# Layer 0 in chunk pairs, denominators of two head pairs at once, expert bias on GpSimd, short arm first

## The diff under test

The list for layer 0 is written out anew: the chunks of scores and of value products go two by two, a pair's first two value products follow its last scores, its last two follow the next pair's first scores, and the other work of neighbouring batches is called at five places per pair, "a" to "e". `z0` is called once for two pairs, with 32 columns per head in place of 64; the copies, transpositions and inverses behind it are made for two pairs at once, and the running sums have two buffers. The expert's bias is no longer a product with a row of ones ahead of each expert product, but is multiplied by the gate and added by GpSimd. The rounded expert weights `ws` lie in the memory of `w0`. The branch has the short list in its first arm, and the wait for the last store stands behind the branch.

```diff
@@ -65,22 +66,33 @@
     def after0(k, at):
-        chosen = [("gate0",)] if k >= first else [("count",)]
-        between = {(1, 0): [("out0",), ("ln", 1)], (1, 1): [("lnb", 1)], (1, 2): [("ht", 1)], (1, 3): chosen,
-                   (2, 0): [("pos",)] if k >= first else [], (2, 1): [("full",)] if k == EARLY - 1 else []}
+        between = {(1, 0): [("out0",), ("ln", 1)], (1, 1): [("lnb", 1)], (1, 2): [("ht", 1)], (1, 3): [("gate0",)],
+                   (2, 0): [("pos",)]}
         for s in between.get(at, ()):
             add(k, *s)
-    def before0(k, at):
-        between = {(1, 1): [("load",)], (1, 3): [("ln", 0)], (2, 0): [("scb",)],
-                   (2, 1): [("lnb", 0)], (2, 2): [("ht", 0)], (2, 3): [("gates",), ("xp",)]}
-        for s in between.get(at, ()):
+    def before1(k, at):
+        for s in {(2, 0): [("ln", 2)], (2, 1): [("lnb", 2)], (2, 2): [("ht", 2)]}.get(at, ()):
             add(k, *s)
-    def before1(k, at):
-        for s in {(2, 0): [("ln", 2)], (2, 1): [("lnb", 2)], (2, 2): [("ht", 2)]}.get(at, ()):
+    def between0(k, at):
+        chosen = [("gate0",)] if k >= first else [("count",)]
+        then = [("pos",)] if k >= first else [("full",)] if k == EARLY - 1 else []
+        for s in {(1, "a"): [("out0",), ("ln", 1)], (1, "c"): [("lnb", 1)], (1, "e"): [("ht", 1)],
+                  (2, "a"): chosen, (2, "b"): then}.get(at, ()):
+            add(k, *s)
+    def opening0(k, at):
+        for s in {(0, "b"): [("load",)], (1, "e"): [("ln", 0)], (2, "b"): [("scb",), ("lnb", 0)],
+                  (2, "c"): [("ht", 0)], (3, "a"): [("gates",), ("xp",)]}.get(at, ()):
+            add(k, *s)
+    def opening1(k, at):
+        for s in {(2, "b"): [("ln", 2)], (2, "c"): [("lnb", 2)], (2, "d"): [("ht", 2)]}.get(at, ()):
             add(k, *s)
     def mix():
...
@@ -102,39 +114,51 @@
         for p in range(PAIRS):
             maxima, turned = ahead(k, p)
             prev = (k, p - 1) if p else (k - 1, PAIRS - 1)
-            for jc in range(NC):
-                add(k, "sc0", p, jc)
-                if jc:
-                    add(k, "sum0", p, jc)
-                elif prev[0] >= 0:
-                    add(prev[0], "pv0", prev[1], NC - 1)
-                if p == jc == 0 and k:
-                    add(k, "v0", 0)
-                    add(k, "v0", 1)
-                if jc:
-                    add(k, "pv0", p, jc - 1)
-                if k == 0 and (p, jc) in ((1, 0), (2, 0)):
-                    add(0, "init", 2 + p)
-                if jc == 1 and prev[0] >= 0:
-                    add(prev[0], "z0", prev[1])
-                if jc == 1 and 0 < PAIRS * k + p <= E1:
-                    add(k, "expert", PAIRS * k + p - 1)
-                if jc in (1, 2):
-                    n = len(maxima) // 2
-                    steps.extend(maxima[n * (jc - 1):n * jc])
-                if jc == 3:
-                    steps.append(turned)
-                    if prev[0] >= 0:
-                        add(prev[0], "zt", prev[1])
-                    project(k, p)
+            n = len(maxima) // 4
+            def beside(spot):
                 if k:
-                    after0(k - 1, (p, jc))
+                    between0(k - 1, (p, spot))
                 if k < last:
-                    before0(k + 1, (p, jc))
+                    opening0(k + 1, (p, spot))
                 else:
-                    before1(first, (p, jc))
+                    opening1(first, (p, spot))
+            add(k, "sc0", p, 0)
+            add(k, "sc0", p, 1)
+            add(k, "sum0", p, 1)
+            steps.extend(maxima[:n])
+            beside("a")
             if prev[0] >= 0:
-                add(prev[0], "rz0", prev[1])
+                add(prev[0], "pv0", prev[1], 2)
+                add(prev[0], "pv0", prev[1], 3)
+                if p % 2 == 0:
+                    add(prev[0], "z0", prev[1] // 2)
+            if p == 0 and k:
+                add(k, "v0", 0)
+                add(k, "v0", 1)
+            if k == 0 and p in (1, 2):
+                add(0, "init", 2 + p)
+            if 0 < PAIRS * k + p <= E1:
+                add(k, "expert", PAIRS * k + p - 1)
+            steps.extend(maxima[n:2 * n])
+            beside("b")
+            add(k, "sc0", p, 2)
+            add(k, "sc0", p, 3)
+            add(k, "sum0", p, 2)
+            add(k, "sum0", p, 3)
+            if prev[0] >= 0 and p % 2 == 0:
+                add(prev[0], "zt", prev[1] // 2)
+            steps.extend(maxima[2 * n:])
+            if prev[0] >= 0 and p % 2 == 0:
+                add(prev[0], "rz0", prev[1] // 2)
+            beside("c")
+            add(k, "pv0", p, 0)
+            add(k, "pv0", p, 1)
+            steps.append(turned)
+            beside("d")
+            project(k, p)
+            beside("e")
     groups = [(k, g) for k in range(first, total) for g in range(G)]
     for n, (k, g) in enumerate(groups):
         prev, nxt = groups[n - 1] if n else None, groups[n + 1] if n + 1 < len(groups) else None
...
@@ -142,7 +166,9 @@
             for hp in range(2):
                 add(k, "sc1", g, jc, hp)
                 if n == jc == hp == 0:
-                    add(last, "pv0", PAIRS - 1, NC - 1)
+                    add(last, "pv0", PAIRS - 1, 2)
+                    add(last, "pv0", PAIRS - 1, 3)
+                    add(last, "z0", HALVES - 1)
                 elif jc == hp == 0:
                     add(prev[0], "pv1", prev[1], NC - 1)
                     add(prev[0], "d1", prev[1])
@@ -155,10 +181,8 @@
                 if n == 2 and not hp:
                     after0(last, (2, jc))
                 if hp == 1:
-                    if n == 0 and jc == 1:
-                        add(last, "z0", PAIRS - 1)
-                    if n == 0 and jc > 1:
-                        add(last, ("zt", "rz0")[jc - 2], PAIRS - 1)
+                    if n == 0 and jc in (1, 2):
+                        add(last, ("zt", "rz0")[jc - 1], HALVES - 1)
                     if n == 1:
                         after0(last, (1, jc))
                     if n == 2:
...
@@ -302,7 +326,7 @@
         bo = sb("bo", [P, D])
         wg = sb("wg", [P, E0])
         we = sb("we", [P, D])
-        be = sb("be", [1, D])
+        be = sb("be", [P, D])
         w1 = sb("w1", [P, 2, 2, G, 3, QR], F32R)
         wv = sb("wv", [P, D])
         biasd = sb("biasd", [P, H1, 2 * P])
...
@@ -343,10 +367,12 @@
         xs = sb("xs", [P, 2, S], F32R)
         V = sb("V", [P, NC, H0 * DH0])
         Pt = sb("Pt", [P, NC, 2, S])
-        PS = sb("PS", [P, 2, S])
+        PS = sb("PS", [P, 2, 2, S])
+        zrow = sb("zrow", [P, S])
+        rzb = sb("rzb", [P, 2, S])
         oT = sb("oT", [P, PAIRS, S])
         att = sb("att", [P, NC, D])
-        rzs = sb("rzs", [P, S // QR])
+        rzs = sb("rzs", [P, 2, S // QR])
         nm0 = sb("nm0", [P, NC, P])
         nm1 = sb("nm1", [P, 2, NC, HG])
         sm = sb("sm", [P, NC, 2, E1])
...
@@ -363,8 +389,9 @@
         hs = sb("hs", [P, NH, S])
         th = sb("th", [P, 2, S])
         acc = sb("acc", [P, NC, D])
-        ws = sb("ws", [P, 2, 2, 2, FF // 2], F32R)
+        ws = (w0[:, :, :].rearrange("p a n -> p (a n)")[:, 0:4 * FF]
+              .rearrange("p (a b k m) -> p a b k m", a=2, b=2, k=2))
         V1 = V[:, :, :].rearrange("p c (h m) -> p c h m", h=H1)
         X1 = [xs[:, i, :] for i in range(2)]
         K1 = [qk[:, i, :, :, :].rearrange("p a b n -> p (a b) n") for i in range(2)]
...
@@ -373,17 +400,17 @@
         pairs_out = [hs[:, 0, :], hs[:, 1, :], oT[:, 2, :], oT[:, 3, :], oT[:, 0, :], oT[:, 1, :]]
-        rz0 = th[:, 0, :]
-        rzb = th[:, 1, :]
+        rz0 = th[:, :, :]
         zt = acc[:, :, :].rearrange("p c d -> p (c d)")
         scb = hs[:, 2, 0:2 * P].rearrange("p (l m) -> p l m", l=2)
         gbo = hs[:, 2, 2 * P:3 * P]
+        gbe = hs[:, 2, 3 * P:4 * P]
         half = att
-        vt = PS[:, 0, :].rearrange("p (c d) -> p c d", c=NC)
-        gbeta = PS[:, 1, 0:D]
-        tv = [PS[:, 1, (1 + i) * D:(2 + i) * D] for i in range(2)]
+        vt = PS[:, 0, 0, :].rearrange("p (c d) -> p c d", c=NC)
+        gbeta = PS[:, 0, 1, 0:D]
+        tv = [PS[:, 0, 1, (1 + i) * D:(2 + i) * D] for i in range(2)]
         fTs = [fT, hT]
...
@@ -514,6 +542,7 @@
         vt_up = signal("vt_up", 1, 0)
         km_up = signal("km_up", HG * G, 0)
         g1_up = signal("g1_up", 1, 0)
+        yb_up = signal("yb_up", 1, 0)
         xb_up = signal("xb_up", 1, 0)
         ws_up = signal("ws_up", 2 * E1, 0)
         pool_a = Chain(sem("pool_a"))
...
@@ -582,12 +611,12 @@
             walk(SHORT, SHORT.steps[:JOINED])
             counts = [c.n for c in chains]
             eng.wait_ge(flag_up.sem, flag_up.at(SHORT, EARLY - 1))
-            with eng.If(eng.value_load(flag[0:1, 0:1], min_val=0, max_val=1) > 0):
-                walk(LONG, LONG.steps[JOINED:])
+            with eng.If(eng.value_load(flag[0:1, 0:1], min_val=0, max_val=1) < 1):
+                walk(SHORT, SHORT.steps[JOINED:])
```

(123 more changed lines are left out.)

## The computation

```python
def _L0_attn_ref(x, Wq, Wk, Wv, Wout, bout):
    ...
    sim = jnp.einsum('bhid,bhjd->bhij', q, k) * SCALE
    attn = jax.nn.softmax(sim, axis=-1)
    out = jnp.einsum('bhij,bhjd->bhid', attn, v)
    out = out.transpose(0, 2, 1, 3).reshape(b, n, h * dh)
    return out @ Wout + bout

def _L0_ffn_ref(x, w_gate, w_expert, b_expert):
    ...
    expert_out = dispatched @ w_expert + b_expert
    combined = combine.reshape(-1, E * C) @ expert_out
    return combined.reshape(B, S, H)

x = L0_attn_x   # [16, 512, 128]
h = _layernorm(x, axis=-1) * (1 + ca) + sa
x = x + ga * _L0_attn_ref(h, ...)
h = _layernorm(x, axis=-1) * (1 + cb) + sb
x = x + gb * _L0_ffn_ref(h, ...)
... # layer 1: attention with 16 heads of 8 and eight experts of 512
```

## Where the time went without the edit

| | before |
|---|---|
| time, median of 3 runs | 616.71 us (616.26 to 616.92) |
| the profiled execution's own time | 614.75 us |
| its span, slowest core | 613.0 us (the cores: 608.7 to 613.0) |
| TensorE matmuls busy | 562.5 us (92%), 3180 records |
| VectorE busy | 376.9 us (61%), 689 |
| ScalarE busy | 336.6 us (55%), 500 |
| GpSimd busy | 264.8 us (43%), 218 |
| chain that ended last | TensorE 67%, VectorE 18%, ScalarE 7%, issue 5% |
| mean granted clock of TensorE on the slowest core | 0.964 |

### Its profile

One profiled execution on the slowest core, in us unless ns is written; L12 is line 12 of the kernel. 1 busy time (PEld: TensorE's weight loads), 2 busy tenths in 40 slices (PEclk: granted clock), 3 DMA queues, 4 the chain that ended last, 5 costly groups with the idle time before them and its releaser, 6 DMA issues.

```text
span 613.0 us, 8757 instructions; the slowest of 8 cores (608.7 to 613.0 us)
## 1 busy us (share of the span) xinstructions
PE 562.5 (92%) x3180; PEld 357.2 (58%) x3180; DVE 376.9 (61%) x689; ACT 336.6 (55%) x500; POOL 264.8 (43%) x218
## 2 busy tenths in 40 slices
PE   6799999999999899988899898798999997989996
PEld 6544456545644456444455445355667776878885
DVE  3557856785678265776674765774653376555555
ACT  4356665656565444536553556375566554556553
POOL 3156743674366235455201012404333444556664
PEclk7899999999999898899997899899999997999999
DMA  7109530000000000000000000000000000000000
GB/s 185 56 2 252 172 93 1 1 18 0 2 2 1 5 1 1 0 1 2 1 2 1 0 1 1 1 2 1 0 1 1 2 0 2 0 18 1 2 1 18
DMA packets 11028, 12.99 MB, mean 21 GB/s; under 512 B 1345, under 2 KB 8802, under 8 KB 10978
## 3 DMA queue, kind: packets, MB, share of 16 engines
q1 hardware_dynamic: 10978, 12.34, 7.4%
HBM read 11.79 MB, written 0.55 MB: 20 GB/s over the span
## 4 chain that ended last, share of the span: by engine, by line
PE 67%; DVE 18%; ACT 7%; issue 5%; POOL 1%; DMA 1%; SPq 0%; POOLq 0%; DVEq 0%; ACTq 0%
PE ring L1318 40%; PE O L1318 13%; PE Y L1318 10%; DVE nm L1190 3%; DVE nm L1063 3%; PE Y L1414 1%; DVE st L1024 1%; ACT nrm L826 1%; ACT th L945 1%; DVE th L1266 1%; DMA Pt<-wmod 1%; PE ring L1589 1%; DVE qk L1057 1%; DVE acc L1288 1%; DVE oT L1083 1%
## 5 line engine op out<-in xcount | busy, mean ns | idle before, releaser
L786 POOL TENSOR_TENSOR hs<-hs,th 128x512 f32<-128x512 f32 x64 | 92.6, 1447 | 107.3 <-DVE th L1266 107.3
L1318 PE MATMUL O<-Pt,V 128*64 128x512 f32 (+1 forms) x512 | 105.3, 620 | 0.2 <-ACT Pt L851 0.2
L1190 DVE TENSOR_REDUCE nm<-ring 128x2 f32<-128x1024 f32 x64 | 76.8, 1220 | 36.8 <-PE ring L1318 36.6
L851 ACT ACTIVATE Pt<-ring 128x1024 f32<-128x1024 f32 x64 | 65.4, 1023 | 62.1 <-PE ring L1318 60.6
L1063 DVE TENSOR_REDUCE nm<-ring 128x2 f32<-128x1024 f32 x64 | 75.2, 1219 | 31.8 <-PE ring L1318 31.7
L1266 DVE SCALAR_TENSOR_TENSOR th<-th,ring 128x512 f32<-128x512 f32 x64 | 44.0, 687 | 80.8 <-ACT th L945 80.8
L1318 PE MATMUL ring<-qk 64*128 64x512 f32 x512 | 83.7, 436 | 6.5 <-DVE qk L1057 2.8
L914 ACT ACTIVATE Pt<-ring 128x1024 f32<-128x1024 f32 x64 | 65.2, 1024 | 40.2 <-PE ring L1318 40.2
L744 POOL TENSOR_TENSOR PS<-PS,Pt 128x1024 f32<-128x1024 f32 x32 | 76.3, 2385 | 17.2 <-ACT Pt L851 16.2
L942 ACT ACTIVATE hs<-ring 128x512 f32<-128x512 f32 x64 | 38.2, 597 | 71.9 <-PE ring L1318 71.9
L1318 PEld LDWEIGHTS ring<-qk 64*128 64x128 f32 x512 | 44.2, 189 | 54.0 <-issue 29.0
(11 more groups left out here) (195 smaller groups left out, 797.7 us busy)
## 6 DMA issues: line engine op xcount, KB each, us to landing
wgu<-wgu SPq DMA_DIRECT2D x8, 512.0 KB, 10.6
wd<-wd SPq DMA_DIRECT2D x8, 256.0 KB, 10.4
biasd<-tabx SPq DMA_DIRECT2D x1, 2048.0 KB, 12.5
xin<-x SPq DMA_DIRECT2D x4, 256.0 KB, 2.8
Pt<-wqkv SPq DMA_DIRECT2D x1, 768.0 KB, 7.4
Pt<-wmod SPq DMA_DIRECT2D x2, 256.0 KB, 5.2
out<-acc SPq DMA_DIRECT2D x4, 128.0 KB, 1.8
wgate<-wmod SPq DMA_DIRECT2D x2, 128.0 KB, 7.2
```

The lines of the kernel that those rows point to most:

```text
L786: pool.tensor_tensor(hs[:, turn(ph, n), :], hs[:, turn(ph, n), :], th[:, n % 2, :], ALU.mult).then_inc(hs_up.sem, 1)
L851: act.activation(Pt[:, jc, :, :], unit(ph, "sc0", p, jc)[:, :, :], EXP, scale=SCALE0).then_inc(p0_up.sem, 1)
L1190: dve.tensor_reduce(nm1[:, g % 2, 2 * half:2 * half + 2, h], unit(ph, "max1", g, k)[:, :, :], X, ALU.max, negate=True).then_inc(max1_up.se ...
L1318: return pe.matmul(o, lhsT, rhs, start=start, stop=stop, **k)
```

## Expected

The prediction took layer 0 to be bounded by TensorE's matmuls; four terms together gave minus 20 us, less 3 us allowed for new waits, making 600 us, 8 times in 10 between 592 and 609 us.

## Timing with the edit

The kernel now needs 2.5% more time.

| | before | after |
|---|---|---|
| time, median | 616.17 us (6 runs, 615.39 to 616.92) | 631.81 us (6 runs, 630.08 to 663.20) |
| the profiled execution's own time | 614.75 us | 630.71 us |
| its span, slowest core | 613.0 us | 629.0 us |
| TensorE matmuls busy | 562.5 us | 545.0 us |
| span less that | 50.5 us | 84.0 us |

The changed kernel is slower: ratio 1.0246, 95% interval 1.0229 to 1.0263, some 15 us. The experiments were timed in other sessions, each beside the kernel before (614.70 or 615.21 us there). So what an edit gains is given as the difference of two ratios to the kernel before, times 616.17 us, and not as the difference of two medians.

What follows compares the result with a forecast made beforehand.

Steps and rivals of the forecast that it cites:

- the narrow sums: Layer 0, sums of the exponentials on TensorE: 64 records of 16.5 us become 32 columns wide, some 9.3 us; minus 7 us.
- the expert's bias: Expert products on TensorE: the bias's 16 records (4.8 us) go and the we products (5.0 us) about halve; minus 7 us.
- fewer changes between kinds of product: Layer 0 score and value chunks two in a row: 32 of 64 starts go; between 3 and 9 us, taken as 4.
- the likely arm first: Branch before the last batch: TensorE stands 2.81 us, then some 4 us at half speed; short arm first gives 2 us back.
- what moves on the other engines costs nothing until it makes TensorE wait: Layer 0: VectorE, ScalarE and GpSimd have a third or more free, so work moved there is free until TensorE waits.
- 3 us of new waits: Allowance against the gains, for four bunched maxima per pair and GpSimd's two bias additions ahead of a VectorE step.
- The way to the other side: TensorE waits for VectorE's last two maxima, 16 times 1.5 us; narrow sums not side by side; about 618 us; slower: 0.05.

## Looking back

### Why the prediction was wrong

Forecast were 600 us, faster; measured were 631.81 us, slower by 2.5%. Gains below are differences of ratios to the kernel before, which took 616.17 us beside the changed kernel and 614.70 or 615.21 us beside the variants; so they differ a little from the differences of the times.

**The main cause.** The denominators of two head pairs at once cost more than they save. With them alone put back to one pair at a time, the changed kernel took 616.16 us, a gain of 14.0 us, although TensorE had 8.1 us of its products back (16.6 against 8.5 us). They cost on VectorE. A turning of 0.70 us and eight reciprocals of 32x16 in 2.05 us, where one of 128x16 took 0.25 us, stand ahead of the last two maxima; in the third pair of a batch the turning back of 1.25 us and multiplications of 1.29 us stand ahead of the next batch's normed input `h`. TensorE waits for both. With one reciprocal in place of the eight (the denominators then stand in wrong places) the kernel took 620.88 us, a gain of 8.9 us from that exchange alone. With that, the turning back and the multiplications moved behind `h` and the split of the layer 1 weights moved away, it took 612.75 us, a gain of 17.4 us in all.

**TensorE's work: right in the main.** The prediction took 7 us off for the narrow sums, 7 us for the expert's bias, and 4 us for fewer changes between kinds of product. The profile shows 16.5 to 8.5 us, 9.8 to 2.3 us, and value products of 105.3 to 97.5 us with score products of 83.7 to 86.9 us, net 4.6 us. In all TensorE's busy time fell by 17.5 us. These figures hold the clock too: the likely arm first took 4.1 us off the same products (562.5 to 558.4 us), and each new wait with the lower clock behind it puts some back. The Trainium skill says in "TensorEngine Tiling (Array Packing)", Key Properties, that changing the tiling mode drains the engine; the trace is in keeping with it, as the value products became shorter when half of the changes went, but shows no drain by itself.

**The branch: right in kind, too small.** The prediction took 2 us off for the likely arm first; it measured 3.3 us in the kernel before with only the arms exchanged and the wait for the last store put behind them (611.07 us).

**The step that failed: "what moves on the other engines costs nothing until it makes TensorE wait", priced at 3 us of new waits.** TensorE stood for 50.5 us before and stands for 84.0 us now, so the new waits are 33.5 us, eleven times the allowance, and they eat the 17.5 us and 16 us more. VectorE was busy for 20.58 of 30 us in the middle of layer 0. That left it a little less than the third that the prediction called free, and the average was read as room. But TensorE has three units of results in PSUM (the ring), each of which VectorE or ScalarE must empty, and a list that each engine follows in order. What counts is how long a piece of VectorE's may stand ahead of the next maxima, and before the change TensorE already waited for them seven times, 2.2 us in all and at most 0.7 us. The diff showed the eight reciprocals, the doubled turning and their new place ahead of the last maxima, and none of it was counted.

**The way to the other side.** It was named as VectorE's last two maxima, 16 times 1.5 us, because four maxima are bunched, and put at about 618 us. Its own terms give more: without the 7 us of the narrow sums the gains are 13 us, and 616.7 less 13 plus 24 us is some 628 us. The place was right, and the bunching was the lesser part of the cause there: with the denominators one pair at a time the same bunching waits for 0.22 us in the first pair, and for 5.0 us over the whole kernel, against 18.7 us.

**Where the rest of the gain went.** With the denominators one pair at a time the kernel has 547.2 us of TensorE's work, 15.3 us less than before, and the likely arm first, and is still no faster than before (ratio 1.0019). Its trace has the 15.3 us: TensorE stands for 67.2 us and not 50.5 us. So of the 33.5 us of new waits about half come with the denominators of two pairs, and 16.7 us stay with the rest of the change. The largest item is the low half of `h`, 7.6 us in four waits, where the kernel before has none of 0.5 us. One reason shows: the multiplications by the denominators stand ahead of it and fall into GpSimd's sums, so that the 16 of them take 29.4 us and not 14.4 us. No run took these waits away one by one.

**Smaller costs.** The split of the layer 1 weights fell between two maxima once, and one of its instructions met a GpSimd sum: a single wait of 3.91 us and half speed after it, a gain of 3.8 us when it was moved away alone (626.54 us). Toward the end of layer 0, in the last batch, TensorE waits for 6.45 and 2.43 us, where the kernel before has no wait of 0.7 us. The bias on GpSimd makes VectorE wait for 1.46 us there, ahead of the positions, the norm and the denominators that all stand ahead of the maxima; with the denominators one pair at a time VectorE doesn't wait for the bias, and TensorE still waits for 2.29 and 3.03 us. The bias was not tried alone, and what it gives on balance is open.

**Another place was worse.** With the denominators' steps moved behind the maxima and the projection the kernel took 643 us: they then kept the projection's result in the ring, and TensorE waited for that for 16.6 us in place of 2.8 us.

### What to carry to other kernels

In a list that every engine follows in order, ask of each new piece what stands right behind it on its own engine and who waits for that; the busy share of an engine (VectorE's was 69% here) says nothing on it. Merging two small jobs to save one engine's work makes one long piece on another, so count its instructions as well as its elements, and take the gain only if the longest piece still fits between two needs of the bounding engine. Put a conditional's likely arm first and measure it: here that gave 3.3 us. Where GpSimd adds in SBUF beside VectorE, look at which of VectorE's operations meet it.

### What the runs showed of the hardware

- A reciprocal of 128x32 took 0.35 us, one of 128x16 0.25 us and one of 32x16 0.245 us. A quarter of the partitions saved nothing, and 16 more elements added 0.10 us, so that some 0.15 us of the 0.25 us would be there at any size (an estimate from these two). The Trainium skill says in "VectorE: DVE Perf Modes", in the section on the TRN2 errata, that an operation from SBUF pays a fixed cost each time, so that many small tiles pay it many times; the trace agrees, with eight pieces in 2.05 us.
- Some of VectorE's operations lasted until a GpSimd addition had ended when they met one: a multiplication of two SBUF inputs took up to 2.4 us in place of 0.69 us, a cast 1.72 us in place of 0.35 us, a subtraction on 16x255 2.40 us in place of 0.34 us. Others beside the same additions did not change: turnings of 128x512 (0.70 us), reciprocals (0.25 us) and reductions of PSUM (1.2 us). The Trainium skill's page "SBUF — State Buffer", in its list on the two sides of SBUF, calls the port pair of the two engines an exclusive lock, held for the whole instruction; the multiplication that began at 96.44 us and ended at 98.81 us, 0.56 us behind GpSimd's two sums, agrees.
- At the branch TensorE stood for 2.81 us when the list that was taken lay in the second arm, and then its clock was at the lower level for a while (mean granted clock 0.56 from 203.6 to 207.3 us; six score records took 1.65 us). When the list lay in the first arm, the trace shows no gap, and six records took 0.96 us.
